# All pairs of a transformer block turned by VectorE blocks and memory, with the second normalisation on GpSimd

## The edit

TensorE no longer turns pairs 0 and 1: all eight pairs go through VectorE blocks and memory, into four landing slots instead of two. `normalise2` leaves VectorE for GpSimd, in half pairs after the phase A steps from 8 on (pairs 0 to 4) and in whole pairs at the start of phase B's steps (pairs 5 to 7). The feed-forward weights are prepared in steps 1 to 7 instead of 3 to 12. In the seam, the table load written for Silu goes, the last copy of the turned probabilities moves from ScalarE to VectorE, one `mean_squares` comes after a copy, and the gate half of one chunk comes ahead of the last probability transposes. The scheduler of transfers issues the loads of turned pairs six pairs ahead, after the stores.

```diff
-    TURNED = 2
+    TURN_SLOTS = 4
-        xn2T_all = sb("xn2T_all", [D, 2, FT])
+        xn2T_all = sb("xn2T_all", [D, TURN_SLOTS, FT])
-        W_STEPS = [NB - 8 + n for n in range(5)]
+        W_STEPS = [2, 3, 4, 5, 7]
...
 # sync engine
-            turn_blocks(2, 0)
-            turn_blocks(3, 1)
+            for m in range(6):
+                turn_blocks(m, m % 2)
             for m in range(NM):
-                if m + 4 < NM:
-                    turn_blocks(m + 4, m % 2)
                 store(m, m % 2)
+                if m + 6 < NM:
+                    turn_blocks(m + 6, m % 2)
...
 # GpSimd
+            def normalise2(m, tiles_of_step=range(FK)):
+
+                if not runs(m, NM):
+                    return
+                if 0 in tiles_of_step:
+                    pool.wait_ge(x1_done, (m + 1) * GB + FREE)
+                    pool.wait_ge(ln2_ready, (m + 1) * GB)
+                    if m >= 3:
+                        pool.wait_ge(blocks_ready, m - 2)
+                for k in tiles_of_step:
+                    t = m * FK + k
+                    last = nc.gpsimd.tensor_scalar(xn2[:, m % 3, k], x1_sb[:, t], neg_mean[:, t:t + 1], rstd2[:, t:t + 1],
+                                                   ALU.add, ALU.mult)
+                if FK - 1 in tiles_of_step:
+                    last.then_inc(xn2_ready, 1)
+
             def step_b(m, u):
 
+                normalise2(m + 3)
                 m = m - 2
...
-            def cast_ffn_weight(i):
-
-                if i in (3, 5):
+            def after_step_a(i):
+
+                if i in (1, 2):
                     pool.wait_ge(wgu_loaded, 16)
-                    nc.gpsimd.tensor_copy(wguT[0][:, i // 5], wguT_int[:, i // 5]).then_inc(w_hi, 1)
-                if i == 7:
+                    nc.gpsimd.tensor_copy(wguT[0][:, i - 1], wguT_int[:, i - 1]).then_inc(w_hi, 1)
+                if i == 6:
                     pool.wait_ge(wd_loaded, 16)
                     nc.gpsimd.tensor_copy(wdT_f[:], wdT_int[:]).then_inc(wd_cast, 1)
 
+                m, half = divmod(i - 8, 2)
+                if m >= 0 and i < A_END + 3:
+                    normalise2(m, range(half * J, (half + 1) * J))
...
 # ScalarE
+                pT_out(A_END - 1, 0)
                 mean_squares(A_END - 2, 1)
-                pT_out(A_END - 1, 0)
                 exponentials(A_END, 1)
-                nc.scalar.activation(table_load[:, 1:2], minus_half[:, 0:1], ACT.Silu)
-                pT_out(A_END, 1)
                 silu_chunk(0, 0, 0)
...
 # VectorE, phase A, phase B and the seam
+                if i in (A_END - 5, A_END - 3):
+                    transpose_blocks((i - A_END + 5) // 2, (i - A_END + 5) // 2)
+
+            def last_pT_out():
+
+                dve.wait_ge(pT_ps, NB)
+                dve.wait_ge(o_ps, NB - 2)
+                nc.vector.tensor_copy(pT[:, A_END % 2], bank_p[:].rearrange("p (t s) -> p t s", t=J)).then_inc(pT_ready, 1)
...
             def step_b(m, u):
-                normalise2(m + 2, u)
-                transpose_blocks(m + 2, u)
                 hidden_chunk(m, 0, u, (u * HC + 0) % 2)
                 hidden_chunk(m, 1, u, (u * HC + 1) % 2)
                 xn2T_lo_out(m + 1, 1 - u)
                 residual2(m - 2, u)
                 hidden_chunk(m, 2, u, (u * HC + 2) % 2)
+                transpose_blocks(m + 3, 1 - u)
...
-                normalise2(0, 0)
...
-                normalise2(1, 1)
+                transpose_blocks(2, 0)
                 residual1(A_END - 2, 1)
-                normalise2(2, 0)
-                transpose_blocks(2, 0)
+                last_pT_out()
                 hidden_chunk(0, 0, 0, 0)
...
-                normalise2(3, 1)
                 transpose_blocks(3, 1)
...
                 hidden_chunk(1, 2, 1, 1)
+                transpose_blocks(4, 0)
...
 # TensorE
-            def transpose_xn2(m, u):
-                if m >= TURNED:
-                    return
...
-                transpose_xn2(0, 0)
                 attend(A_END - 2, 1)
                 scores(A_END, 1)
...
                 attend(A_END - 1, 0)
+                pe.wait_ge(cv_ready, NB)
+                gate_up(0, 1, 0, 1, exact_hi, banks=(0,))
                 transpose_probs(A_END, 1)
-                pe.wait_ge(cv_ready, NB)
-                gate_up(0, 1, 0, 1, exact_hi)
-                transpose_xn2(1, 1)
+                gate_up(0, 1, 0, 1, exact_hi, banks=(1,))
                 attend(A_END, 1)
```

More of the change, by code:

```diff
@@ L208, in sandwich_block @@
         xn2_ready = sem("xn2_ready")
-        xn2_turned_ready = sem("xn2_turned_ready")
         first_tile_ready = sem("first_tile_ready")
@@ L212, in sandwich_block @@
         blocks_stored = sem("blocks_stored")
-        xn2T_landed = [sem("xn2T_landed0"), sem("xn2T_landed1")]
+        xn2T_landed = [sem(f"xn2T_landed{n}") for n in range(TURN_SLOTS)]
         y_scaled = sem("y_scaled")
         y_added = sem("y_added")
-        xn2T_ps = sem("xn2T_ps")
         xn2T_hi = sem("xn2T_hi")
@@ L230, in sandwich_block @@
         FREE = 2
-        W_STEPS = [NB - 8 + n for n in range(5)]
+        W_STEPS = [2, 3, 4, 5, 7]
         A_END = NB - 1
-        assert W_STEPS[-1] == A_END - 3 and A_END % 2
+        assert A_END % 2
         def run_phase_a(eng, step_a, first, after=None):
@@ L298, in xn2T_source @@
         def xn2T_source(m, u):
-            if m < TURNED:
-                return bank_t[:]
-            return xn2T_all[:, u].rearrange("d (b k e) -> d k b e", b=P // Q, k=FK)
+            return xn2T_all[:, m % TURN_SLOTS].rearrange("d (b k e) -> d k b e", b=P // Q, k=FK)
         def xn2T_split(n, m, u):
-            if m < TURNED:
-                return xn2T[n][:, u]
             return xn2T[n][:, u].rearrange("d (k b e) -> d k b e", b=P // Q, k=FK)
@@ L358, in turn_blocks @@
             def turn_blocks(m, u):
-                sp.wait_ge(blocks_ready, m - TURNED + 1)
-                rows = xn2_rows[m - TURNED]
+                sp.wait_ge(blocks_ready, m + 1)
+                rows = xn2_rows[m]
                 sp.dma_start(rows, xn2_blocks[:, u].rearrange("p c k e -> p (c k e)")).then_inc(blocks_stored, 16)
[L363 to L367, removed]
+                sp.wait_ge(blocks_stored, (m + 1) * 16)
+                if m >= TURN_SLOTS:
+                    sp.wait_ge(xn2T_ready, m - TURN_SLOTS + 1)
+                sp.dma_start(xn2T_all[:, m % TURN_SLOTS].rearrange("d (b f) -> d b f", b=P // Q),
+                             rows.rearrange("(b q) (c f) -> (q c) b f", b=P // Q, c=D // Q)).then_inc(xn2T_landed[m % TURN_SLOTS], 16)
             def store(m, u):
@@ L484, in step_b @@
                                             ALU.add).then_inc(y_added, 1)
-            def cast_ffn_weight(i):
-                if i in (3, 5):
+            def after_step_a(i):
+                if i in (1, 2):
                     pool.wait_ge(wgu_loaded, 16)
-                    nc.gpsimd.tensor_copy(wguT[0][:, i // 5], wguT_int[:, i // 5]).then_inc(w_hi, 1)
-                if i == 7:
+                    nc.gpsimd.tensor_copy(wguT[0][:, i - 1], wguT_int[:, i - 1]).then_inc(w_hi, 1)
+                if i == 6:
                     pool.wait_ge(wd_loaded, 16)
                     nc.gpsimd.tensor_copy(wdT_f[:], wdT_int[:]).then_inc(wd_cast, 1)
-            run_phase_a(pool, step_a, -5, after=cast_ffn_weight)
+                m, half = divmod(i - 8, 2)
+                if m >= 0 and i < A_END + 3:
+                    normalise2(m, range(half * J, (half + 1) * J))
+            run_phase_a(pool, step_a, -5, after=after_step_a)
             for i in range(A_END - 2, A_END + 4):
@@ L501, in _ @@
                                             ALU.subtract).then_inc(wd_ready, 1)
+                after_step_a(i)
             run_phase_b(pool, step_b)
@@ L598, in xn2T_hi_out @@
                     return
[L599 to L602, removed]
+                act.wait_ge(xn2T_landed[m % TURN_SLOTS], (m // TURN_SLOTS + 1) * 16)
                 if not isinstance(m, int) or m >= 2:
@@ L876, in step_a @@
                 ffn_weight_scalars(i)
-            def normalise2(m, u):
-                if not runs(m, NM):
-                    return
[L882 to L896, removed]
+                if i in (A_END - 5, A_END - 3):
[4 more added lines that the diff above has]
+                nc.vector.tensor_copy(pT[:, A_END % 2], bank_p[:].rearrange("p (t s) -> p t s", t=J)).then_inc(pT_ready, 1)
             def transpose_blocks(m, u):
@@ L901, in transpose_blocks @@
                     return
-                dve.wait_ge(xn2_turned_ready, m - TURNED + 1)
-                if m >= TURNED + 2:
-                    dve.wait_ge(blocks_stored, (m - 1 - TURNED) * 16)
+                dve.wait_ge(xn2_ready, m + 1)
+                if m >= 2:
+                    dve.wait_ge(blocks_stored, (m - 1) * 16)
                 nc.vector.transpose(xn2_blocks[:, u].rearrange("p c k e -> p k c e"),
@@ L1161, in step_a, with gate_up @@
```

(10 more changed lines are left out.)

## The computation

```python
def _layernorm(x, axis=-1, eps=1e-05):
    m = jnp.mean(x, axis=axis, keepdims=True)
    v = jnp.var(x, axis=axis, keepdims=True)
    return (x - m) / jnp.sqrt(v + eps)

# attention, one head of width 128
out = softmax((x @ Wq.T + bq) @ (x @ Wk.T + bk).T / sqrt(128)) @ (x @ Wv.T + bv)
# feed-forward, hidden width 384, integer weights times 1/127
out = (silu(x @ w_gate.T) * (x @ w_up.T)) @ w_down.T

x = x + _layernorm(attention(_layernorm(x)))
x = x + _layernorm(feed_forward(_layernorm(x)))
```

## Baseline

| | |
|---|---|
| time, median of 3 | 111.92 us (111.84 to 111.97) |
| profiled execution | 111.74 us, its span 109.9 us |
| TensorE (PE) busy | 103.5 us, 94% |
| VectorE (DVE) busy | 89.7 us, 82% |
| ScalarE (ACT) busy | 84.6 us, 77% |
| GpSimd (POOL) busy | 56.8 us, 52% |
| chain that ended last | PE 79%, DVE 7%, POOL 3%, DMA 3%, ACT 3% |
| granted TensorE clock | 1.00 over the span |

### Profiler output for the unedited kernel

The page is one execution under the profiler, slowest core; times in us unless marked ns, Lnnn a source line. Parts: engine busy times, 40 slices in busy tenths (PEclk is TensorE's granted clock), DMA queues, the critical chain, the costliest instruction groups (busy, mean ns, idle before and its releaser), DMA issues.

```text
span 109.9 us, 2453 instructions
## 1 busy us (share of the span) xinstructions
PE 103.5 (94%) x689; PEld 93.4 (85%) x689; DVE 89.7 (82%) x289; ACT 84.6 (77%) x321; POOL 56.8 (52%) x125
## 2 busy tenths in 40 slices
PE   6889999999999999999999999999999999999950
PEld 6868799999999999999997769999999999988940
DVE  0588997689989899999989989999999993736271
ACT  5533769899999999998989999877676767676540
POOL 4265456675867778544326108782424242424680
PEclk9999999999999999999999999999999999999999
DMA  1899600306733050300000034323535353202053
GB/s 54 244 341 380 246 3 7 88 11 87 271 12 92 1 95 4 70 25 3 6 0 0 0 118 158 98 108 95 191 98 194 101 191 95 96 5 91 15 173 111
DMA packets 10991, 10.93 MB, mean 99 GB/s; under 512 B 1505, under 2 KB 9057, under 8 KB 10977
## 3 DMA queue, kind: packets, MB, share of 16 engines
q1 hardware_dynamic: 10688, 10.50, 31.7%
q10 hardware_dynamic: 288, 0.26, 0.7%
HBM read 7.08 MB, written 3.68 MB: 98 GB/s over the span
## 4 chain that ended last, share of the span: by engine, by line
PE 79%; DVE 7%; POOL 3%; DMA 3%; ACT 3%; issue 1%; SPq 1%; POOLq 0%
PE bank_o L1148 11%; PE bank_p L1203 9%; PE bank_o L1203 7%; PE bank_q L1105 7%; PE bank_k L1124 6%; PE bank_v L1111 6%; PE bank_s L1124 6%; PE bank_p L1137 6%; PE bank_q L1185 5%; PE bank_k L1185 5%; PE bank_v L1185 5%; PE bank_s L1185 4%; DMA x_sb<-in_L_attn_x 3%; POOL rs_y L480 2%; DVE xn L894 2%; PE bank_t L1094 2%
## 5 line engine op out<-in xcount | busy, mean ns | idle before, releaser
L462 POOL TENSOR_TENSOR rstd_all<-var_all,minus_half 128x4 f32<-128x4 f32 (+1 forms) x24 | 22.6, 942 | 7.7 <-ACT square_o L534 3.9
L1148 PE MATMUL bank_o<-cv,pT 128*128 128x129 f32 x128 | 17.9, 282 | 0.0
L1148 PEld LDWEIGHTS bank_o<-cv,pT 128*128 128x128 f32 x128 | 15.5, 191 | 0.7 <-ACT pT L572 0.7
L545 ACT ACTIVATE square_x<-x_sb,neg_mean 128x128 f32<-128x128 f32 x32 | 12.6, 402 | 0.5 <-DVE x_sb L852 0.5
L1203 PEld LDWEIGHTS bank_o<-wdT,hid 128*128 128x128 f32 x96 | 11.8, 192 | 0.6
L572 ACT ACTIVATE pT<-bank_p 128x512 f32<-128x512 f32 x16 | 9.6, 597 | 3.1 <-PE bank_p L1137 3.0
L1203 PE MATMUL bank_o<-wdT,hid 128*128 128x128 f32 x96 | 11.8, 275 | 0.0
L483 POOL TENSOR_TENSOR y_out<-y_out,x_sb 128x256 f32<-128x256 f32 x6 | 4.4, 729 | 13.8 <-ACT y_out L615 13.8
L1203 PEld LDWEIGHTS bank_p<-wdT,hid 128*128 128x128 f32 x84 | 10.5, 191 | 0.6
L923 DVE SCALAR_TENSOR_TENSOR hid<-silu_g,bank_s 128x512 f32<-128x512 f32 x12 | 8.1, 678 | 3.3 <-ACT silu_g L624 3.2
L923 DVE SCALAR_TENSOR_TENSOR hid<-silu_g,bank_k 128x512 f32<-128x512 f32 x12 | 8.2, 684 | 3.1 <-ACT silu_g L624 3.1
(11 more groups left out here) (131 smaller groups left out, 277.4 us busy)
## 6 DMA issues: line engine op xcount, KB each, us to landing
x_sb<-in_L_attn_x SPq DMA_DIRECT2D x3, 512.0 KB, 6.5
xn_rows<-xn_blocks SPq DMA_DIRECT2D x6, 256.0 KB, 2.0
xn2T_all<-xn_rows SPq DMA_DIRECT2D x6, 256.0 KB, 2.7
out_x<-y_out SPq DMA_DIRECT2D x6, 256.0 KB, 2.1
rstd_bc<-rstd_rows SPq DMA_DIRECT2D x5, 256.0 KB, 3.8
xT_sb<-in_L_attn_xT SPq DMA_DIRECT2D x2, 512.0 KB, 6.6
wguT_int<-in_L_ffn_w_gate_upT SPq DMA_DIRECT2D x1, 384.0 KB, 7.8
out_x<-y_out SPq DMA_DIRECT2D x3, 128.0 KB, 2.0
```

Source lines behind the costliest of these rows:

```text
L462: nc.gpsimd.tensor_tensor(rstd, var, minus_half[:, 0:var.shape[1]], ALU.pow).then_inc(rstd_ready, 1)
L545: last = nc.scalar.activation(square_x[:, u, j:j + 1], x1_sb[:, t, :], ACT.Square, bias=neg_mean[:, t], accum_out=ssq_x[:, u, j:j + 1])
L1148: last = nc.tensor.matmul(bank_o[u][:, j * (D + 1):(j + 1) * (D + 1)], pT[:, u, t, j * P:(j + 1) * P], cv[:, u, t, 1:D + 2], start=(t == 0 ...
```

## Measured

Run time went up by 2.4%.

The changed kernel took 114.56 us (median of four, 114.40 to 114.73) against 111.88 us before: ratio 1.0236, 95% interval 1.0218 to 1.0254, 2.4% slower. The forecast was 111.3 us, in a range of 110.7 to 112.2. The profiled execution took 114.73 us, its span 112.9 us.

What follows compares the result with a forecast made beforehand. The prediction took TensorE to set the time: 111.92 us less 1.0 for the removed transposes plus 0.4 given back at a gate matmul makes 111.3 us, range 110.7 to 112.2.

Steps and rivals of the forecast that it cites:

- the lateness of the first `pow` of phase B: On GpSimd: this `pow`, ended at 73.96 us before, should end near 74.95; the gate matmul then gives back 0.4 us.
- TensorE sets the time: Whole kernel: TensorE is busy for 94% of the span; only work taken from it or new waits put on it count.
- eight transposes less are worth 1.0 us: TensorE, pairs 0 and 1: the removed transposes held it for 0.44 and 0.58 us, 1.0 us in all.
- the weight work would fit into VectorE's gaps in the earlier steps: Phase A: weight work moved to earlier steps should fit into VectorE's small gaps there; no time was added for it.
- ten tiles ahead of the first `pow` of phase B would give back 0.4 us: GpSimd, end of phase A and start of phase B: ten tiles of 0.25 us, 2.5 us, delay TensorE's gate matmul 0.4 us.
- The way to a slower time that it did name: GpSimd tiles of 0.40 us: ten cost 1.5 us more, third hidden chunk 1.9 us late, 112.8 us; no chance of its own.

## Afterwards

### Why the prediction was wrong

The main cause of the slower time is two waits of TensorE for hidden chunks, 1.42 and 1.41 us, made by where the normalisation stands in GpSimd's queue. With the same 32 tiles on GpSimd, but those of three pairs moved to earlier places, both gaps were gone and the kernel took 111.32 us instead of 114.56, a little under the 111.9 us of the kernel before.

The prediction forecast a faster kernel, 111.3 us. Two of its steps failed: the lateness of the first `pow` of phase B, which it sized at 0.4 us of lost time, and the block transposes in VectorE's queue, whose wait for GpSimd it put at nothing.

Start of the same instructions of TensorE, in us; the last column is the kernel with three pairs moved.

| | before | changed | difference | pairs moved |
|---|---|---|---|---|
| attention of the sequence ahead of the first removed transposes | 52.18 | 52.44 | +0.26 | 52.33 |
| first down matmuls | 66.60 | 65.91 | -0.69 | 65.81 |
| second down matmuls, behind the first gap | 68.95 | 69.87 | +0.92 | 68.08 |
| down matmuls of pair 2, behind the second gap | 77.61 | 80.28 | +2.67 | 76.99 |
| last down matmuls | 101.69 | 104.53 | +2.84 | 101.26 |

- That TensorE sets the time and that only its own work or its waits count: this held. VectorE got rid of 7.4 us of work and the kernel became slower all the same, by the waits of TensorE.
- That eight transposes less are worth 1.0 us: this held as far as the stretch tells. Between the first two lines of the table the changed kernel wins 0.95 us (from +0.26 to -0.69), in spite of a 0.33 us wait for the copy that had moved to VectorE. The seam was reordered in the same stretch, so the 0.95 us are not the transposes' alone.
- That the weight work would fit into VectorE's gaps in the earlier steps: nearly. The attention group of one early step started at 20.75 us instead of 20.67, that of two steps later at 27.15 instead of 26.89, and 0.26 us are left at the end of phase A. With three pairs moved, the same two stood at -0.03 and +0.15 us, so in both kernels 0.18 us arise between them. The traces of both show where, and it is not in VectorE's gaps: a weight cast on GpSimd (0.51 us from 20.22 in the changed kernel) now runs beside a small subtraction of VectorE, which took 0.46 us instead of 0.14. ScalarE's exponentials waited 0.23 us for the bias made from it and started at 21.04 us instead of 20.64, its next copy of turned probabilities at 23.31 instead of 23.07, and the attention that reads the copy at 23.97 instead of 23.75. No run put the cast back.
- That ten tiles ahead of the first `pow` of phase B would give back 0.4 us: the place was right and the size wrong. A tile was taken as 0.25 us, from a cast of 384 columns that took 0.50. It took 0.44 us, and four beside a busy VectorE took 2.20, so the ten took 4.87 us (0.89 three times and 2.20) and not 2.5. GpSimd also began that stretch 0.7 us earlier than before and not 1.0 (64.88 instead of 65.56 us), and its gaps took up 0.2 us and not 0.5. The `pow` ended at 77.95 us, not at 74.95; 2.4 of these 3.0 us are the tiles. The gap of TensorE was 1.41 us.
- What the prediction left out is the first gap. It looked for the `pow` alone as GpSimd's way to hold TensorE up. The block transposes were a second one: that of pair 3 stands in VectorE's queue ahead of a hidden chunk, and waits for a half pair that GpSimd reaches only after its own wait of 2.62 us for ScalarE. With only that half pair moved one step earlier the gap was gone and the kernel took 113.67 us.
- The way to a slower time that it did name, tiles of 0.40 us because the two engines slow each other, came to 112.8 us. The tile was indeed that long, but mostly without VectorE's doing: two took 0.89 us while VectorE stood idle.

With three pairs moved the gain is 0.5 us and not 1.0. By the last column of the table that kernel wins 1.02 us in the seam (from +0.15 to -0.87 us at the second down matmuls), but comes into it 0.15 us late, and gives 0.44 us back behind it (-0.62 us at the down matmuls of pair 2, -0.43 at the last). The loss begins at the hidden chunk behind the first `pow` of phase B, which still ends 0.7 us later than before; that it is the cause of all 0.44 us was not tried.

### What to carry to other kernels

Work that moves to an idle engine inherits that engine's queue: list what each of its waits is for, and put work whose inputs have long been there ahead of the wait, not behind it. Then ask on every other engine what stands in the queue behind the instruction that waits for the moved work; an instruction that nobody needs soon (here a block transpose) can hold up the one behind it that the busiest engine needs. The price of an operation is taken from the same operation and kind of operands, or else counted with a range that covers a large fixed part.

### What the runs showed of the hardware

The normalisation with two scalars per partition took GpSimd 0.44 us for 128 columns (two in 0.89) and 0.38 us for 64 (two in 0.77). If the rest goes by the columns, about 0.33 us of it doesn't depend on them; this is an estimate from these two sizes. VectorE did a tile of the same operation in about 0.28 to 0.31 us (four in 1.11 to 1.24), and four in 1.54 to 1.56 us where GpSimd's addition to the output ran beside them.

When VectorE's subtraction of the low part, which reads two operands from SBUF, ran beside such tiles on GpSimd, one of the tiles took twice its time. Changed kernel, timeline:

```profile
56.16 1.31 POOL L474 TENSOR_SCALAR xn<-x_sb,neg_mean,rstd 128x128 f32<-128x128 f32 x2
56.42 0.72 DVE L912 TENSOR_TENSOR xn2T_lo<-xn2T_all,xn2T_hi 128x512 fp32r<-128x512 f32 x1 [0.81 <-ACT xn2T_hi L618]
57.07 0.41 DVE L854 TENSOR_TENSOR cv<-bank_v,wcv_bias 128x258 f32<-128x258 f32 x1
...
74.50 2.20 POOL L474 TENSOR_SCALAR xn<-x_sb,neg_mean,rstd 128x128 f32<-128x128 f32 x4
74.82 0.69 DVE L912 TENSOR_TENSOR xn2T_lo<-xn2T_all,xn2T_hi 128x512 fp32r<-128x512 f32 x1
...
80.06 1.74 POOL L474 TENSOR_SCALAR xn<-x_sb,neg_mean,rstd 128x128 f32<-128x128 f32 x4
```

Two tiles take 1.31 us here instead of 0.89, 0.42 us more; and four at 74.50 us, with the same subtraction at 74.82, took 2.20 instead of the 1.74 of four that ran at 80.06 us. In both places it is the tile that began while the subtraction ran: it took 0.90 and 0.91 us, and the one before it 0.45. The Trainium skill, page SBUF — State Buffer, section "SBUF: two separate sides", says that VectorE and GpSimd have one pair of ports in common, that whichever begins first holds it for a whole instruction (VectorE among other cases with two SBUF inputs, against a GpSimd instruction that reads SBUF) and that the other stands still meanwhile. The tiles that began second agree: with the subtraction over at about 57.1 us, one more tile of 0.44 us ends at about 57.5, where the two tiles end (56.16 + 1.31 = 57.47). The subtraction does not show the rule: it began 0.26 and 0.32 us into a tile and took 0.72 and 0.69 us, against 0.68 to 0.69 us with no tile beside it.

In phase A VectorE was the one that took longer. Changed kernel, timeline:

```profile
20.22 0.51 POOL L501 CAST wguT_hi<-wguT_int 128x384 fp32r<-128x384 int32 x1
20.28 0.46 DVE L836 TENSOR_TENSOR neg_max<-neg_part,cv 128x2 f32<-128x2 f32 x1
```

This subtraction of two columns, with both operands in SBUF, took 0.14 to 0.16 us in every other step. Beside the cast it ended when the cast did (20.74 and 20.73 us).
